# First feed-forward of a two-layer decoder: its second bias as a count of steps on TensorE, wide rounding, and context keys built earlier

### Which function is being tuned?

```python
def quant_linear(x, w, b):                       # first feed-forward, both of its layers
    s_in = max(max(x), 1e-8) / 255;      xq = clip(round(x / s_in), 0, 255) * s_in
    s_w = max(max_row |w|, 1e-8) / 127;  wq = clip(round(w / s_w), -128, 127) * s_w
    bq = round(b / (s_in * s_w)) * (s_in * s_w)
    return xq @ wq.T + bq

x = layernorm(x + linear_attention(x))                    # 16 heads of 8
x = layernorm(x + cross_attention(x, ctx))                # keys and values: 32 context rows per batch
x = layernorm(x + quant_linear(relu(quant_linear(x, w1, b1)), w2, b2))
x = layernorm(x + causal_attention(x))
x = layernorm(x + cross_attention_2(x, ctx))
x = layernorm(x + ternary_feed_forward(x))                # x: (2, 512, 128) float32
```

### Which lines change?

- The second bias of the first feed-forward is loaded as one column. GpSimd rounds it to a count of steps in short operations on one column; TensorE adds the counts into the same PSUM banks as the product (a matmul of 512 columns per batch), and the residual multiplies both by the step. The rows on GpSimd and VectorE and the biased copies `XB` go.
- Rounding works on all four chunks (first batch) or two chunks (second batch) per instruction.
- The context's keys and the first layer's values are multiplied ahead of the first attention's key-value products, and VectorE builds the first `KB` and `VB` there.
- Stacked queries and keys come back in three reads (2, 2 and 4 pairs of heads).
- TensorE gets two times four matmuls that only keep it busy (`keep_warm`) around the hidden maximum.

```diff
...
 RING = 8
-STACKED = (slice(0, 2), slice(2, PAIRS))
+STACKED = (slice(0, 2), slice(2, 4), slice(4, PAIRS))
 def unit(n):
...
           sp.dma_start(dst, src).then_inc(sem(n + "_loaded"), 16)
+      sp.dma_start(b2[:, :], rows[R_AT["res2"][0]:R_AT["res2"][1]].rearrange("(p o) -> p o", o=1)).then_inc(sem("b2_loaded"), 16)
       for b in range(B):
...
                                    bounce[b, u].rearrange("r d s n -> (d s) r n")[:, pairs, :]
-                                   ).then_inc(sem(f"{name}_stacked{b}{part}"), 16)
+                                   ).then_inc(sem(f"stacked{b}{part}"), 16)
       for b in range(B):
...
       ln_pool(1)
-      pool.wait_ge(sem("wrow_ready"), 1)
+      pool.wait_ge(sem("b2_loaded"), 16)
+      pool.wait_ge(sem("w2n_scaled"), 1)
       pool.wait_ge(sem("h_scales"), 1)
-      step(nc.gpsimd.tensor_scalar(irow[:, :], iwrow[:, :], fs[:, 7:8], None, ALU.mult))
-      step(nc.gpsimd.tensor_tensor(brow[:, :], row("res2"), irow[:, :], ALU.mult))
-      step(nc.gpsimd.tensor_scalar(brow[:, :], brow[:, :], ROUND, ROUND, ALU.add, ALU.subtract))
-      step(nc.gpsimd.tensor_scalar(srow[:, :], wrow[:, :], fs[:, 6:7], None, ALU.mult))
-      step(nc.gpsimd.tensor_tensor(brow[:, :], brow[:, :], srow[:, :], ALU.mult))
-      for b in range(B):
-          nc.gpsimd.tensor_tensor(XB[:, batch(b), :], X[0][:, batch(b), :], brow[:, :].unsqueeze(1).to_broadcast([P, TB, D]),
-                                  ALU.add).then_inc(sem("xbq_ready"), 1)
+      step(nc.gpsimd.tensor_scalar(icol[:, :], winv[:, FC:FC + 1], fs[:, 7:8], None, ALU.mult))
+      step(nc.gpsimd.tensor_scalar(bint[:, :], b2[:, :], icol[:, 0:1], ROUND, ALU.mult, ALU.add))
+      nc.gpsimd.tensor_scalar(bint[:, :], bint[:, :], ROUND, None, ALU.subtract).then_inc(sem("bint_ready"), 1)
+      nc.gpsimd.tensor_scalar(scol[:, :], ws[:, FC:FC + 1], fs[:, 6:7], None, ALU.mult).then_inc(sem("scol_ready"), 1)
       def split_maxima(g):
...
           nc.scalar.activation(comp[:, b, :], con_in[:, b, :], ACT.Exp, bias=eps1[:, 0:1]).then_inc(sem("comp_ready"), 1)
+      act.wait_ge(sem("xk_psum"), 2)
+      for n in range(2):
+          nc.scalar.activation(xk[:, n, :], ps[:, 7, n * 64:n * 64 + 64], ACT.Identity,
+                               bias=C[:, 3:4] if n == 0 else 0.0).then_inc(sem("xk_ready"), 1)
       for b in range(B):
...
       att_copy(0, 1)
-      for n in range(2):
-          act.wait_ge(sem("xk_psum"), 2)
-          nc.scalar.activation(xk[:, n, :], ps[:, 7, n * 64:n * 64 + 64], ACT.Identity,
-                               bias=C[:, 3:4] if n == 0 else 0.0).then_inc(sem("xk_ready"), 1)
       act.wait_ge(sem("xv_psum"), 2 * B)
-      nc.scalar.copy(vrow[:, 1, :, :], split(ps[:, 6, B * D:2 * B * D], D)).then_inc(sem("xv_saved"), 1)
+      nc.scalar.copy(vrow[:, 1, :, :], split(ps[:, 6, D:(B + 1) * D], D)).then_inc(sem("xv_saved"), 1)
       ln_apply(0)
...
           nc.scalar.activation(HH[:, sl], HH[:, sl], ACT.Identity, scale=fs[:, 7:8]).then_inc(sem("h_scaled"), 1)
+      act.wait_ge(sem("srow_psum"), 1)
+      nc.scalar.copy(srow[:, :], ps[:, 4, 0:D]).then_inc(sem("srow_ready"), 1)
       ln_apply(2)
...
               dve.wait_ge(sem("rows_loaded"), 16)
-              dve.wait_ge(sem("xv_saved"), 1)
-              step(nc.vector.tensor_tensor(vrow[:, 0, :, :], split(ps[:, 6, 0:B * D], D),
+              dve.wait_ge(sem("xv_psum"), B)
+              step(nc.vector.tensor_tensor(vrow[:, 0, :, :], split(ps[:, 6, D:(B + 1) * D], D),
                                            row("xbv").unsqueeze(1).to_broadcast([P, B, D]), ALU.add))
...
           nc.vector.tensor_tensor(v, v, heads(comp[:, b, :]), ALU.mult).then_inc(sem("vcomp_ready"), 1)
+      block_keys(0)
+      block_values(0)
       for b in range(B):
...
       int8_scales("w2n", False, FC)
-      block_keys(0)
-      block_values(0)
       cross(1, 0)
...
       nc.vector.tensor_tensor(bq1[:, :], bq1[:, :], sc1[:, :], ALU.mult).then_inc(sem("f1_scales"), 1)
-      dve.wait_ge(sem("srow_psum"), 1)
-      step(nc.vector.tensor_copy(wrow[:, :], ps[:, 4, 0:D]))
-      nc.vector.reciprocal(iwrow[:, :], wrow[:, :]).then_inc(sem("wrow_ready"), 1)
       for n in range(FC * B):
...
       dve.wait_ge(sem("h_scales"), 1)
-      for j in range(FC):
-          sl = slice(j * T, j * T + S)
-          last = nc.vector.tensor_scalar(HH[:, sl], HH[:, sl], fs[:, 7:8], ROUND, ALU.mult, ALU.add)
-      step(last)
-      for j in range(FC):
-          sl = slice(j * T, j * T + S)
-          last = nc.vector.tensor_scalar(HQ[:, sl], HH[:, sl], ROUND, 255.0, ALU.subtract, ALU.min)
-      last.then_inc(sem("hq_ready"), 1)
-      for j in range(FC):
-          sl = slice(j * T + S, (j + 1) * T)
-          dve.wait_ge(sem("h_scaled"), j + 1)
-          last = nc.vector.tensor_scalar(HQ[:, sl], HH[:, sl], ROUND, ROUND, ALU.add, ALU.subtract)
+      hidden, quantised = (split(a, T)[:, :, 0:S] for a in (HH[:, :], HQ))
+      step(nc.vector.tensor_scalar(hidden, hidden, fs[:, 7:8], ROUND, ALU.mult, ALU.add))
+      nc.vector.tensor_scalar(quantised, hidden, ROUND, 255.0, ALU.subtract, ALU.min).then_inc(sem("hq_ready"), 1)
+      for a in range(2):
+          dve.wait_ge(sem("h_scaled"), 2 * a + 2)
+          hidden, quantised = (split(x, T)[:, 2 * a:2 * a + 2, S:T] for x in (HH[:, :], HQ))
+          last = nc.vector.tensor_scalar(quantised, hidden, ROUND, ROUND, ALU.add, ALU.subtract)
       last.then_inc(sem("hq_ready"), 1)
...
           dve.wait_ge(sem("y_psum"), B * 2 + b + 1)
-          dve.wait_ge(sem("xbq_ready"), b + 1)
+          dve.wait_ge(sem("srow_ready"), 1)
           step(nc.vector.tensor_tensor(RES[:, batch(b), :], split(bank(6 + b), D),
                                        srow[:, :].unsqueeze(1).to_broadcast([P, TB, D]), ALU.mult))
-          step(nc.vector.tensor_tensor(RES[:, batch(b), :], RES[:, batch(b), :], XB[:, batch(b), :], ALU.add))
+          step(nc.vector.tensor_tensor(RES[:, batch(b), :], RES[:, batch(b), :], X[0][:, batch(b), :], ALU.add))
       layer_norm(2, ffn_residual)
...
           mm(ps[:, 4 + b, D:D + H], ones[:, :], compsum[:, b, :], start=True, stop=True).then_inc(sem("kv_psum"), 1)
+      def context_keys():
+          pe.wait_ge(sem("con_clipped"), B)
+          for n in range(2):
+              mm(ps[:, 7, n * 64:n * 64 + 64], w(f"xk{n}"), CT[:, :], start=True, stop=True).then_inc(sem("xk_psum"), 1)
+      def context_values(n):
+          if n == 0:
+              pe.wait_ge(sem("con_clipped"), 1)
+              pe.wait_ge(sem("w_loaded"), 16)
+              pe.wait_ge(sem("ctx_loaded"), 16)
+              pe.wait_ge(sem("ctxrep_ready"), 1)
+          for b in range(B):
+              mm(ps[:, 6, tile(1 + b)], CR[:, b, :, :].rearrange("p a k -> p (a k)"), w(f"xv{n}"),
+                 start=True, stop=True).then_inc(sem("xv_psum"), 1)
       def linear_out(b):
+          pe.wait_ge(sem(("vb_ready", "xk_ready")[b]), b + 1)
           pe.wait_ge(sem("kvm_ready"), b + 1)
...
       pe.wait_ge(sem("ones_set"), 1)
+      context_values(0)
+      context_keys()
       pe.wait_ge(sem("v_biased"), B)
...
       linear_out(1)
-      pe.wait_ge(sem("w_loaded"), 16)
       attention_tail(0)
-      pe.wait_ge(sem("ctx_loaded"), 16)
-      for n in range(2):
-          mm(ps[:, 7, n * 64:n * 64 + 64], w(f"xk{n}"), CT[:, :], start=True, stop=True).then_inc(sem("xk_psum"), 1)
-      pe.wait_ge(sem("ctxrep_ready"), 1)
-      for n in range(2):
-          for b in range(B):
-              mm(ps[:, 6, tile(2 * n + b)], CR[:, b, :, :].rearrange("p a k -> p (a k)"), w(f"xv{n}"),
-                 start=True, stop=True).then_inc(sem("xv_psum"), 1)
+      context_values(1)
       pe.wait_ge(sem("identB_ready"), 1)
...
       pe.wait_ge(sem("xT_ready"), B * 1 + 1)
-      mm(ps[:, 4, 0:D], ws[:, FC:FC + 1].to_broadcast([P, P]), k("ident"), start=True, stop=True).then_inc(sem("srow_psum"), 1)
       pe.wait_ge(sem("wT_ready"), 2)
...
           mm(bank(n % 4), WQT["w1n"][:, tile(j)], XQT[:, b * S:(b + 1) * S], start=True, stop=True).then_inc(sem("fh_psum"), 1)
+      keep_warm(bank(7), 4)
       pe.wait_ge(sem("hmax_ready"), 1)
       spread(ps[:, 5, 0:P], fs[:, 1:2]).then_inc(sem("hall_psum"), 1)
-      for b in range(B):
+      keep_warm(bank(7), 4)
+      for b in range(B):
+          if b == 0:
+              pe.wait_ge(sem("bint_ready"), 1)
+          mm(split(bank(6 + b), D), bint[:, 0:1].to_broadcast([P, P]), k("ident").unsqueeze(1).to_broadcast([P, TB, P]),
+             start=True, stop=False, skip_group_check=True)
+          if b == 0:
+              pe.wait_ge(sem("scol_ready"), 1)
+              spread(ps[:, 4, 0:D], scol[:, 0:1]).then_inc(sem("srow_psum"), 1)
           pe.wait_ge(sem("hq_ready"), b + 1)
...
                   last = mm(bank(6 + b)[:, tile(i)], HQ[:, j * T + t * P:j * T + (t + 1) * P], WQT["w2n"][:, tile(j)],
-                            start=(j == 0), stop=(j == FC - 1))
```

(16 more changed lines are left out.)

### What does the profiler show before the change?

How to read it: one execution, slowest core, us unless ns; L and a number is a source line. 1 busy time by engine, 2 the same in 40 slices (tenths; PEclk the granted TensorE clock), 3 DMA queues, 4 the chain that set the end, 5 groups by cost and what they waited for, 6 DMA issues and landing times.

```text
span 275.1 us, 4797 instructions
## 1 busy us (share of the span) xinstructions
PE 198.5 (72%) x1906; PEld 123.9 (45%) x1908; DVE 173.4 (63%) x428; ACT 117.6 (43%) x184; POOL 82.0 (30%) x124
## 2 busy tenths in 40 slices
PE   8999999498845422944578999999987989123560
PEld 3799995353633122522333455454453636111340
DVE  0522358564587899566696888881227524889894
ACT  2811014117044632360025787779943370227652
POOL 8061005990730082860122222122005100510002
PEclk9975579779995555596555999999999999857555
DMA  7990000000000000169987000000000000000002
GB/s 207 376 236 1 0 2 1 0 2 0 2 0 0 1 1 1 60 213 158 258 146 89 4 2 4 4 3 4 3 2 0 2 2 0 0 0 0 2 1 76
DMA packets 12246, 12.84 MB, mean 47 GB/s; under 512 B 1552, under 2 KB 11280, under 8 KB 12224
## 3 DMA queue, kind: packets, MB, share of 16 engines
q1 hardware_dynamic: 11712, 12.44, 18.6%
q0 software_dynamic: 512, 0.10, 0.2%
HBM read 8.77 MB, written 3.67 MB: 45 GB/s over the span
## 4 chain that ended last, share of the span: by engine, by line
PE 45%; DVE 28%; ACT 7%; POOL 6%; DMA 6%; issue 5%; SPq 1%; another core or an unknown queue 0%; POOLq 0%; DVEq 0%; ACTq 0%
PE ps L1440 6%; PE ps L1418 3%; DMA KU<-bounceK 3%; DVE stats L724 3%; DMA QS<-NSTA 2%; PE ps L1245 2%; PE ps L1389 2%; PE ps L1118 2%; POOL rstd L443 2%; PE ps L1234 2%; DVE hmax L919 2%; DVE X L738 2%; ACT X L539 2%; PE ps L1451 2%; PE ps L1374 2%
## 5 line engine op out<-in xcount | busy, mean ns | idle before, releaser
L443 POOL TENSOR_TENSOR rstd<-varp,half 128x4 f32<-128x4 f32 x12 | 12.2, 1018 | 93.6 <-DVE varp L732 93.6
L1389 PE MATMUL ps<-KU,QS 48*128 48x512 bf16 (+3 forms) x128 | 18.5, 357 | 11.2 <-DMA KU<-bounceK 9.1
L671 ACT ACTIVATE HH<-ps 128x1024 f32<-128x1024 f32 x20 | 19.9, 1022 | 13.1 <-PE ps L1374 13.1
L1374 PE MATMUL ps<-cornerB,pickrowsB 64*128 64x128 bf16 (+1 forms) x320 | 23.0, 224 | 0.0
L975 DVE TENSOR_REDUCE negm<-ps 128x2 f32<-128x1024 f32 x16 | 19.3, 1218 | 5.6 <-PE ps L1374 5.3
L671 ACT ACTIVATE KU<-ps 128x1024 f32<-128x1024 f32 x20 | 20.0, 1030 | 5.7 <-PE ps L1374 5.7
L539 ACT ACTIVATE X<-RES,nbias,rstd 128x128 f32<-128x128 f32 x24 | 9.9, 482 | 25.0 <-POOL nbias L446 25.0
L1374 PEld LDWEIGHTS ps<-cornerB,pickrowsB 64*128 64x128 bf16 x320 | 16.5, 106 | 8.5 <-issue 3.1
L527 POOL DMA_DIRECT2D QS<-NSTA x16 | 9.3, 580 | 34.6 <-ACT NSTA L666 34.6
L1418 PE MATMUL ps<-QS,KU 51*128 51x512 bf16 (+3 forms) x128 | 16.4, 319 | 1.6 <-DMA QS<-NSTA 0.7
L977 DVE TENSOR_REDUCE negm<-ps 128x2 f32<-128x768 f32 x16 | 15.2, 953 | 3.2 <-PE ps L1374 3.1
(11 more groups left out here) (243 smaller groups left out, 480.5 us busy)
## 6 DMA issues: line engine op xcount, KB each, us to landing
QS<-bounceQ SPq DMA_DIRECT2D x4, 288.0 KB, 6.3
KU<-bounceK SPq DMA_DIRECT2D x4, 288.0 KB, 7.6
K<-in_consts SPq DMA_DIRECT2D x1, 836.0 KB, 10.1
W<-in_wT SPq DMA_DIRECT2D x1, 832.0 KB, 6.9
bounceQ<-scratch SPq DMA_DIRECT2D x2, 384.0 KB, 5.9
bounceK<-scratch SPq DMA_DIRECT2D x2, 384.0 KB, 6.2
R<-in_rows SPq DMA_DIRECT2D x1, 704.0 KB, 7.7
XTQ<-in_xT SPq DMA_DIRECT2D x1, 512.0 KB, 3.3
```

What stands on the lines that cost most here:

```text
L443: power = nc.gpsimd.tensor_tensor(rstd[:, sl], varp[:, sl], half[:, sl], ALU.pow)
L671: nc.scalar.activation(probabilities(m), banks(place2(m)).rearrange("p a b -> p (a b)"), ACT.Exp, scale=SCALE).then_inc(sem("aexp_ready"), 1)
L1374: last = mm(o[:, :, HALF * a:HALF * (a + 1)], pickrowsB[half, 2 * which + a, :], cornerB[half, 2 * which + a, :].unsqueeze(1).to_broadcast ...
L1389: mm(s[:, u, at:at + P * (i + 1)], QS[rows, pair, tile(t0 + i)], KS[rows, pair, t0 * P:(t0 + i + 1) * P], start=at == 0, stop=False, skip_ ...
```

### How fast was the old version?

| | |
|---|---|
| time, median of 3 (lowest to highest) | 276.97 us (275.42 to 277.75) |
| profiled execution: its time, and the span of its records | 276.99 us, 275.1 us |
| TensorE matmuls busy | 198.5 us (72%) |
| VectorE busy | 173.4 us (63%) |
| ScalarE busy | 117.6 us (43%) |
| GpSimd busy | 82.0 us (30%) |
| chain that ended last, by engine | PE 45%, DVE 28%, ACT 7%, POOL 6%, DMA 6%, issue 5% |

### What happened to the run time?

Change in run time: -4.3%.

| | before | after |
|---|---|---|
| time, median (lowest to highest) | 277.36 us (275.42 to 277.95), 4 runs | 265.73 us (264.19 to 269.07), 4 runs |
| ratio, 95% interval | | 0.957 (0.948 to 0.967) |
| profiled execution: its time, span | 276.99 us, 275.1 us | 264.25 us, 262.4 us |
| timed again later, in turn | 275.45 us (272.48 to 276.99), 11 runs | 268.33 us (263.84 to 270.70), 6 runs |
| ratio, 95% interval | | 0.965 (0.958 to 0.972) |

A run more than 1.5% above the fastest of its kernel in the same series counts as slow and stays out of the ratios, while the medians hold every run. So the second series gives 7.1 us by its medians and 9.7 us by its ratio (0.035 of 275.45).

The account below looks back on a forecast made before the run. Three hand-overs were taken to bound the kernel: cross-attention keys and values, hidden-layer rounding, and reads of stacked queries and keys. Gains of 1.6 + 2.0 + 1.5 = 5.1 us gave 272.0 us, range 268.5 to 275.5.

Parts of the forecast that it names:

- 1.5 for the reads: Causal attention's stacked queries and keys: a smaller second read ends VectorE's 2.52 us wait; 1.5 of 2.5 us counted.
- Net gain 1.6: Cross-attention keys and values built early: TensorE's idle time removed, less the cost of eight added passes; 1.6 us gained.
- 3.6 us off for the wait: Cross-attention: TensorE's idle 3.65 us before the second batch's transposes goes when keys and values are built early.
- 2.0 us back for the passes: Ahead of the first attention's key-value products: eight more fp32 matmul passes on a gapless TensorE cost 2.0 us.
- I keep 2.0 of this: Feed-forward hidden-layer rounding: wide form frees VectorE about 3.3 us earlier, count matmuls give part back; 2.0 us gained.

### Why the prediction fell short of the gain

**The main cause.** The largest gain is the cross-attention with its keys and values built early. The two stages from the first residual to the cross-attention's own took 15.99 + 19.67 us before and 10.41 + 18.94 after, 6.3 us less. The first of them took the same 10.41 to within 0.01 us in every profile of a kernel that had this part, also with this part alone (270.51 us against 276.73), and 14.91 when the keys alone were put back late. The second cause is the third read of stacked queries and keys: 30.78 us became 27.70, and 27.17 with this part alone. Given back were 0.74 us in the feed-forward and about 1 us for the passes put in front. Besides, the first residual came 4.3 us sooner in spite of those passes, of 12.7 us between the two profiles in all; no work that was moved explains that, and its cause is open.

**The steps that failed.** The prediction added up 1.6 us net for the keys, 2.0 for the rounding and 1.5 for the reads. "Net gain 1.6" was the step that left it short: 3.6 us off for the wait, where the two stages lost 6.3, and 2.0 us back for the passes, where the first residual came 1.0 us later. "I keep 2.0 of this", for the rounding, had the wrong sign: that stage grew by 0.74 us. And no term stood for the time ahead of the first residual.

**Keys early: mechanism right, gain undersized.** The prediction took 3.6 us off for TensorE's wait of 3.65 us. With the wait kept but filled with busy matmuls the stage took 14.27 us, so taking the wait away was worth 14.27 - 10.41 = 3.9 us. The term left out is what the wait did to the clock: TensorE worked at the granted clock 1.00 ahead of the wait; it fell to 0.50 in the wait or in the 1.3 us behind it and stayed there for 3.4 to 6.9 us in all five profiled kernels that kept the wait without more busy matmuls. In none with early keys, nor with the wait filled, did it fall there. That was 15.99 - 14.27 = 1.7 us more in this stage, and visible beforehand: the transposes after the wait took 1.09 us, those of the first batch, ahead of it, 0.66.

```profile
45.72 0.66 PE L1104 MATMUL ps<-K,X 128*128 128x128 f32 x4 [0.21 <-ACT X L539]
```

The remaining 0.7 us, in the next stage, were not tried. The eight passes were busy for 2.15 us, near the 2.0 of the prediction, but cost about half of that: with this part alone the first residual came at 41.29 us against 40.25. The clock came back at 37.5 us against 37.4, so what the passes pushed behind that time ran at the high level.

**Rounding: wrong sign.** The prediction read the slow narrow rounding beside GpSimd's bias rows as interference, and expected the wide form to free VectorE about 3.3 us earlier. The reading fits the trace of before: of the second batch's four equal roundings the two beside GpSimd's additions of 512 columns took 1.49 and 1.48 us, the other two 0.50 and 0.67. And VectorE was freed: from the hidden scales to the end of the rounding it took 3.75 us in place of 7.47, and the second batch's roundings 1.28 in place of 3.90. The Trainium skill says in "SBUF — State Buffer", section "Who interferes with whom", that VectorE and GpSimd share a pair of ports, and that when VectorE works in a mode that uses both pairs, whichever of the two issued first holds the shared one for its whole instruction. The trace fits, now with GpSimd as the one that waits: its one-column operations took 1.29 and 1.64 us beside VectorE's wide ones, and 0.29 after them. The step that failed took VectorE's free time for the stage's gain. It priced the count's matmul (1.9 us, measured 2.07) but not the operations that make the count. They ended 3.84 us into the stage, just after VectorE's rounding (3.75), and only then came the count and the product (1.91 us), one after the other at the low clock: the stage grew from 7.39 to 8.13 us. With the same operations on VectorE, at most 0.21 us each, it took 4.39; part of that is a higher clock. On the whole kernel's time that gain was not seen (ratio to the kernel before 0.958, against 0.957).

**Reads: right, undersized.** VectorE's second group of maxima started 2.6 us sooner against the first (5.79 us behind it in place of 8.40). The prediction kept 1.5 of 2.5 us, for fear that the maxima's write-back would stay behind the next batch's reads. It did not: 3.1 us arrived in the stage, with TensorE's wait of 0.7 us for the write-back among them. Over all ten profiles the stage took 27.2 to 28.1 us with the third read and 30.5 to 34.0 without.

**What no term of the sum covered.** In ten profiles TensorE's clock fell at 16.3 to 19.1 us and came back at 28.5 to 37.9, and where it fell before 17.5 it was low for 20.5 us. The ten busy matmuls at the very start, the same in all kernels, already took from 3.77 to 4.45 us. The Trainium skill says in "TensorE: Matmul & The Clock Gate", section "What's actually happening", that how many matmuls run at the low clock at a kernel's start changes from run to run of the same kernel. The two profiles of the changed kernel agree: 4.21 and 3.95 us. A kernel with nothing changed but one memset of an unused column had the ratio 1.000, and the kernel before ranged from 271.3 to 278.2 us. So a few microseconds between two series of runs are not the change's alone: the three parts by themselves (keys, second bias with the rounding, reads) took 6.2, 2.9 and 5.0 us off the median, 14.1 together, where the whole change took 11.6 and, timed again, 7.1 (11.8 and 9.7 by the ratios). The whole change lies above the 5.1 predicted in either series.

**What stays open.** All five profiles with the new second bias had their clock fall at 18.1 us or later, and all five without it at 17.9 or earlier. This part puts only one small load and other places in memory ahead of that time. Chance alone is not shown. Profiles of kernels that do the same work there had nearly the same front: the clipped sums of the first attention came at 25.24 and 25.22 us in the kernel before and the one with nothing changed, at 22.08 and 22.06 in the two of the changed kernel, and at 22.08 and 22.09 in the two that have the new bias but not the early keys. But it was one or two profiles of each, and the runs of one kernel spread by 2 to 8 us. So the share of the first 4.3 us that belongs to the change is not known.

### What carries over to other kernels?

Price an idle stretch of TensorE by what follows it too: compare the same instruction after the wait and elsewhere; if it is slower there, the wait costs its length and the low clock behind it. A small operation moved to GpSimd was small here only while VectorE ran no wide operation beside it; when the next stage waits for it, VectorE ahead of them is the place to try, as it made this stage shorter. And before a difference of a few microseconds is given to a change, compare the stages that the change does not touch.

### What was not expected of the hardware?

TensorE's granted clock fell to 0.50, its level of 1.2 GHz, while the engine was busy without a gap: from 17 to 37 us of the kernel before each stretch of 4 us has 4.00 us of matmuls. Ahead of the fall and up to 28.4 us it ran mostly fp32 matmuls of 16 columns, and ahead of the rise ones of 128. Eight passes of 16 columns took 1.87 us at that level and 1.04 at the high one.
